# Gated cross-attention and routed FFN on one core: scores of two steps, and gate and up of two chunks, back to back on TensorE, with another preparation and another step table

## The chip, the core and the metric

The kernel runs on 1 core of one Trainium2 chip. The metric is device microseconds of one execution. A core has a matrix engine (TensorE, PE in the profile; its weight loads are shown apart as PEld), VectorE (DVE), ScalarE (ACT), GpSimd (POOL) and SyncE (SP), which here mostly issues DMA transfers. Each engine works through its own program in order; they wait for each other by semaphores. Operands lie in SBUF, and TensorE writes its products to PSUM banks.

## What is computed

The reference, cut to what matters (4 batches of 512 tokens, width 128, 16 heads of 8, context of 77 tokens, 8 experts of 64, 2 chosen):

```python
# attention: q from layernorm(x), k and v from the context
sim = einsum('bhqd,bhkd->bhqk', q, k) / sqrt(8)
sim = where(mask, finfo.min, sim)
out = einsum('bhqk,bhkd->bhqd', softmax(sim), v)
x = x + tanh(g_xattn) * (out @ W_O + b_O)
# FFN on y = layernorm(x)
logits = y @ Wr + expert_bias
top_v, top_i = top_k(logits, 2)          # rw = softmax(top_v) at top_i
h = silu(gate) * up                       # of each expert, 128 -> 64
out = sum_e rw[e] * (h_e @ Wd[e]) + (silu(y @ Sg) * (y @ Su)) @ Sd
x = x + tanh(g_ffn) * out
```

## The kernel before

Three stages follow each other: a preparation, 40 attention steps and 20 FFN chunks; two more turns end the work (`LAG = 2`). The 16 heads are 4 groups of 4. Each engine has one block of code that first does its part of the preparation and then runs a loop `for now in range(CHUNKS + FFN)`.

**Preparation.** TensorE transposes the normalised rows of batch 0 (`t1`, l.1057; ScalarE copies them out as XNT, l.597), multiplies the masked context with its mixing matrix (`first_context`, l.1067; `context`, l.1075), computes keys (`keys_k`, l.1090, and their bias row, l.1095) and query products of the four groups (`first_queries`, l.1084). Queries and keys are held as a high part and a remainder: ScalarE writes the high part (l.626 for queries, l.638 for keys), VectorE the remainder (l.786, l.797), and ScalarE spreads the keys by head with a mask, KX (`kx`, l.646). Then 12 units of row maxima are computed for batch 0: products on TensorE (l.1115) into three PSUM banks that are used in turn (`dring`), maxima on VectorE (`maximum`, l.814). `split_max` (l.821, 822) and `max_rows` (l.1123, 829 on VectorE, 696 on ScalarE) put them back into the query operand QX, so that the scores come out with their maximum taken off. Only then does the first score start. VectorE also applies the LN of batches 0 and 1 (`ln1_apply`, l.771). `spin` (l.1045) is a product of the identity with itself whose result nobody reads; it stands at several places to keep TensorE at work, 52 times.

**Attention steps.** A step is one chunk of scores (`scores`, l.1133) with the exponential on ScalarE (`exp`, l.655). Ten steps (`CH`) make a batch. There are two score banks (`sring`), so score n waits until exp n−2 has read its bank. When all scores of a lump of heads are there, `weigh` (l.1149) multiplies probabilities and values, four 32-column tiles at a time. Between them stands the work for later batches: maxima, queries, keys, values (`keys_vr`, l.1103), and for earlier ones: `project` (l.1159), transposes for the FFN (`t2`, l.1165), router logits (l.1175, 1176; VectorE writes their operand X2L, l.868), the picks of experts on VectorE, routing weights on GpSimd (l.496 to 507, ending with RHL). A query of a later batch goes the way TensorE (l.1062), ScalarE (`qh`, l.603), VectorE (`ql`), then 12 DMA transfers that SP issues one by one (`send_q`, l.379) into QX.

**FFN chunks.** A batch has five: four pairs of experts and the shared one. `gate_up` makes six products (`split_product`, l.1187: three for gate into `sring`, three for up into one of two `dring` banks), ScalarE takes silu (l.706), VectorE multiplies with up and the routing weights (l.974, HID), and `down` (l.1229) makes eight small products two turns later. The routing weights of a chunk are spread by a product of RWT and SELE (l.1204); VectorE multiplies it into AR (l.969). There is one bank for it, so the next such product waits until AR was made. RWT comes from RHL by a transposition on TensorE (`routing_rows`, l.1182).

**What sets the order.** A table written by hand, `STEP` (l.99 to 131), gives for each kind of work and each batch the step of the loop in which every engine does it (`due`); `MAX_RUN` says how many units of maxima each step takes (`max_due`), and `drain_order` derives the sequence in which the `dring` banks are used. TensorE's loop reads, cut to its head:

```python
for now in range(CHUNKS + FFN + LAG):
    ...
    if now < CHUNKS:
        ...
        scores(now)
    elif now < CHUNKS + FFN:
        ...
        gate_up(now - CHUNKS)
    for b, n in max_due(now):
        ...
```

## Time and profile before

| | us |
|---|---|
| three runs | 158.19, 158.22, 158.5 |
| median | 158.22 |
| the profiled execution | 158.17 |
| its span on the core | 156.4 |
| around the span | 1.77 |
| PE busy in the span | 147.2 (94%) |
| PEld busy | 104.8 (67%) |
| DVE busy | 110.7 (71%) |
| ACT busy | 75.9 (49%) |
| POOL busy | 48.8 (31%) |
| first score starts | 30.36 |

The table's first lines are whole executions; the rest is of the one profiled execution, whose times start at the span's start. A busy share is a mean over the three stages. The rows further below are read like this: start and duration in us, engine, line of the kernel, operation, what it writes and reads, shape, and in brackets the idle time of the engine ahead of it with what ended it.

### The profile page before, as it was taken

The page shows a single profiled execution, that of the slowest core. Times are in us where ns is not written, and L with a number is a line of the kernel's source. Part 1 is how long each engine was busy: PE and PEld are TensorE (multiplying, and loading weights), DVE is VectorE, ACT ScalarE, POOL GpSimd, SP SyncE. Part 2 cuts the span into 40 slices and gives each one's busy share as a digit, 9 for nine tenths or more (in the row PEclk, how much of TensorE's full clock was granted, in tenths as well). Part 3 has the DMA queues.
Part 4 walks back from the last instruction along what each step waited for, and adds up shares of the span by engine and source line. Part 5 has one row for each costly group of instructions (what it writes and reads, how often), then busy time and mean ns, then how long its engine had stood idle before and what let it go on. Part 6 is the DMA issues. An engine that isn't in the chain of part 4 may idle for free.

```text
span 156.4 us, 2743 instructions
## 1 busy us (share of the span) xinstructions
PE 147.2 (94%) x932; PEld 104.8 (67%) x932; DVE 110.7 (71%) x310; ACT 75.9 (49%) x135; POOL 48.8 (31%) x90
## 2 busy tenths in 40 slices
PE   5999999899999999989996999999999999999992
PEld 5964979786544657544542263368988898978892
DVE  1747599888996587978895166368888878765652
ACT  3338944674599667572737665372221332131310
POOL 7078100337504970304642003520284003500000
PEclk9999999999999999999999999999999999999999
DMA  3685002420043003400000750000840100100012
GB/s 109 166 226 145 13 0 52 101 50 6 4 105 92 0 6 84 101 17 0 6 0 4 170 98 4 0 0 4 192 81 2 67 0 2 52 19 0 0 69 67
DMA packets 9541, 8.27 MB, mean 53 GB/s; under 512 B 4291, under 2 KB 6455, under 8 KB 9527
## 3 DMA queue, kind: packets, MB, share of 16 engines
q1 hardware_dynamic: 8744, 7.85, 20.3%
q10 hardware_dynamic: 783, 0.25, 0.6%
q8 instruction: 7, 0.11, 0.3%
q14 instruction: 7, 0.06, 0.1%
HBM read 4.65 MB, written 1.08 MB: 37 GB/s over the span
## 4 chain that ended last, share of the span: by engine, by line
PE 78%; ACT 8%; DVE 8%; issue 2%; DMA 2%; DVEq 0%; ACTq 0%
PE acc L1149 12%; PE sring L1133 8%; PE dring L1187 8%; PE sring L1187 8%; PE dring L1115 6%; PE dring L1229 6%; PE acc L1229 4%; PE sring L1045 4%; PE post L1159 3%; PE dring L1103 3%; ACT QX L696 2%; ACT PROB L655 2%; DMA MASKT<-in_mask_BxS_bk 2%; PE dring L1095 2%; DVE MX L814 2%
## 5 line engine op out<-in xcount | busy, mean ns | idle before, releaser
L814 DVE TENSOR_REDUCE MX<-dring 128x6 f32<-128x462 f32 (+1 forms) x48 | 25.2, 577 | 5.6 <-PE dring L1115 5.5
L655 ACT ACTIVATE PROB<-sring 128x512 f32<-128x512 f32 (+1 forms) x40 | 22.9, 591 | 12.5 <-PE sring L1133 12.1
L706 ACT ACTIVATE XNT<-sring 128x512 f32<-128x512 f32 x20 | 11.8, 597 | 34.1 <-PE sring L1187 34.1
L1149 PE MATMUL acc<-PROB,VBD 128*32 128x512 f32 x192 | 25.0, 603 | 0.0
L1133 PE MATMUL sring<-QX,KX 128*128 128x512 f32 (+1 forms) x48 | 20.4, 469 | 2.9 <-ACT QX L696 2.0
L1133 PEld LDWEIGHTS sring<-QX,KX 128*128 128x128 f32 (+1 forms) x48 | 8.1, 186 | 21.4 <-issue 12.1
L1115 PE MATMUL dring<-KX,QX 96*128 96x308 f32 (+1 forms) x80 | 16.7, 314 | 0.7 <-DVE KS L797 0.3
L1115 PEld LDWEIGHTS dring<-KX,QX 96*128 96x128 f32 x80 | 12.8, 191 | 3.0 <-DVE MX L814 1.5
L496 POOL TENSOR_TENSOR EX<-EULER,DM 128x4 f32<-128x4 f32 x4 | 4.5, 1133 | 32.5 <-DVE DM L897 32.5
L974 DVE TENSOR_TENSOR PROB<-AR,dring 128x512 f32<-128x512 f32 x16 | 11.0, 686 | 0.6
L1229 PE MATMUL dring<-WDG,PROB 128*128 128x128 f32 x80 | 10.6, 276 | 0.0
L1229 PEld LDWEIGHTS dring<-WDG,PROB 128*128 128x128 f32 x80 | 10.2, 192 | 0.6
L448 POOL TENSOR_SCALAR VE<-MV 128x4 f32<-128x4 f32 x6 | 1.4, 240 | 28.8 <-DVE MV L757 28.7
L969 DVE TENSOR_TENSOR AR<-XNT,acc 128x512 f32<-128x512 f32 x8 | 5.5, 688 | 5.8 <-PE acc L1204 4.7
L1187 PE MATMUL sring<-X2H,WGUH 128*128 128x512 f32 x20 | 9.5, 475 | 0.0
L487 POOL TENSOR_TENSOR VBD<-BD,VER 128x640 f32<-128x640 f32 x4 | 5.1, 1264 | 14.1 <-ACT VER L621 11.8
L646 ACT ACTIVATE KX<-KS,MK 96x308 fp32r<-96x308 f32 x16 | 8.1, 544 | 1.2 <-DVE KS L797 1.2
L1229 PE MATMUL acc<-WDG,PROB 128*128 128x128 f32 x60 | 8.4, 276 | 0.0
L1187 PE MATMUL dring<-X2H,WGUH 128*128 128x512 f32 x20 | 8.1, 405 | 0.2 <-DVE PROB L974 0.2
L1045 PE MATMUL acc<-ID 128*128 128x128 f32 x34 | 6.8, 394 | 1.6 <-POOL ID L437 1.6
L1229 PEld LDWEIGHTS acc<-WDG,PROB 128*128 128x128 f32 x60 | 7.9, 191 | 0.5
L1149 PEld LDWEIGHTS acc<-PROB,VBD 128*32 128x32 f32 x192 | 4.1, 108 | 5.9 <-issue 4.3
(178 smaller groups left out, 308.7 us busy)
## 6 DMA issues: line engine op xcount, KB each, us to landing
QX<-rw_dram SPq DMA_DIRECT2D x4, 512.0 KB, 5.9
QX<-QH SPq DMA_DIRECT2D x24, 64.0 KB, 2.0
X<-in_x SPq DMA_DIRECT2D x4, 256.0 KB, 3.2
QX<-QL SPq DMA_DIRECT2D x12, 64.0 KB, 2.0
out<-XN SPq DMA_DIRECT2D x3, 256.0 KB, 2.0
WGU<-in_L_ffn_Wg SPq DMA_DIRECT2D x1, 256.0 KB, 4.3
WGU<-in_L_ffn_Wu SPq DMA_DIRECT2D x1, 256.0 KB, 4.3
WD<-in_L_ffn_Wd SPq DMA_DIRECT2D x1, 256.0 KB, 2.8
```

The costliest lines, as they stand in the source:

```text
L646: act.activation(KX[0:KR, b % QB].rearrange("p (g c) -> p g c", g=G)[:, :, LK * h:LK * h + LK], KS[:, b % 2].bitcast(F32), ACT.Copy, scale ...
L655: act.activation(PROB[0:rows, n % PR], sring[n % 2][0:rows, :], ACT.Exp, scale=DH ** -0.5).then_inc(exp_ready, 1)
L706: act.activation(SL[:, n % 2], sring[n % 2][:], ACT.Silu).then_inc(silu_ready, 1)
L814: v.tensor_reduce(MX[:, b, t, h0:h1], bank[:, 0:(h1 - h0) * LK].rearrange("p (h k) -> p h k", k=LK), AX.X, ALU.max).then_inc(drained, 1)
L969: v.tensor_tensor(AR[:, n % 2], SL[:, n % 2], rw_bank[:], ALU.mult).then_inc(ar_ready, 1)
L974: v.tensor_tensor(HID[:, hid_slot(n)], AR[:, n % 2], bank[:], ALU.mult).then_inc(drained, 1)
L1045: pe.matmul(bank[:, 0:P], ID[:], ID[:], start=True, stop=True)
L1115: last = pe.matmul(bank[:, LK * (h - h0):LK * (end - h0)], QX[0:KR, b % QB, g, P * t:P * t + P], KX[0:KR, b % QB, at:at + LK * (end - h)], ...
L1133: last = pe.matmul(sring[n % 2][0:rows, :], KX[:, b % QB, at:at + rows], QX[:, b % QB, g], start=(k == 0), stop=(k == len(parts) - 1))
L1149: pe.matmul(bank[GR * k:GR * k + GR, :], VBD[0:rows, b % QB, c, half, at:at + GR], PROB[0:rows, (CH * b + i) % PR], start=(part == 0), sto ...
L1187: last = pe.matmul(bank[:], wt[:, w, at], xt[:, b], start=(k == 0), stop=(k == 2))
L1229: last = pe.matmul(bank[:, D * t:D * t + D], HID[:, hid_slot(n), P * t:P * t + P], WDG[:, c], start=(k == 0 and t in first), stop=(k == FC ...
```

## The change

It has four parts.

1. *Score pairs.* At even steps TensorE takes the scores of this step and of the next one back to back; odd steps have none. The waits for a batch's maxima rows and indicator go along (`score_step`).
2. *Gate and up pairs.* At even FFN chunks `gate_up` of two chunks is issued back to back, and the downs come after them.
3. *Preparation.* The bias row of the keys is issued first (`key_bias`, now ahead of the key products in every batch). The query product of group 0 comes right behind the transposes, then the keys, then groups 1 and 2; group 3 after the third unit of maxima. VectorE writes the KX of group 0 itself (`first_keys`), so that the first four units wait for that alone; ScalarE writes groups 1 to 3. The selection constants (TILE, SELE0, SELE, SEL) are made at the very start on VectorE, the applies of batch 0 are dealt out between the operations on the mask, the copy of the mask (INV) and the four applies of batch 1 move to ScalarE. `context(0)` stands ahead of unit 4, `t1(1)` ahead of unit 6, `q(1)` ahead of unit 9, `context(1)` behind unit 11; its copies on ScalarE move behind exp(1). The maxima rows of batch 0 are copied in two halves of two groups each, and scores 0 and 1 wait for the first half only. GpSimd clears the padding of KX after the mixing. `spin` stands 28 times.
4. *Table.* `STEP` and `MAX_RUN` move much of the other work by a step or two; routing transpositions now fall on odd FFN chunks.

```diff
-MAX_RUN = [[], [0, 3, 4, 5, 0], [0, 3, 3, 3, 0, 2, 1], [1, 3, 3, 2, 1, 0, 2]]
+MAX_RUN = [[], [0, 3, 4, 5, 0], [0, 3, 3, 2, 0, 2, 2], [2, 2, 3, 2, 1, 1, 1]]
...
-    "mt": [None, 7, 18, 28],
+    "mt": [None, 6, 18, 27],
...
-    "rt": [28, 41, 46, 54],
+    "rt": [28, 41, 49, 53],
...
+assert all(at < CHUNKS or (at - CHUNKS) % 2 for at in STEP["rt"])
...
+            xnt(0)
             first_context()
-            xnt(0)
-            keys_high(0)
             act.wait_ge(d_bq, 48)
             first_queries(0)
+            keys_high(0)
+            first_rstd(1)
+            first_queries(1)
             kx(0)
-            first_rstd(1)
-            for g in range(1, G):
-                first_queries(g)
+            first_queries(2)
+            first_queries(3)
+            act.wait_ge(shift_ready, 1)
+            for t in range(NT):
+                act.activation(XN[:, 1, t], X[:, 1, t], ACT.Identity, scale=RS1[:, 1, t:t + 1], bias=SHIFT[:, t:t + 1]).then_inc(xn1_ready, 1)
             context(0)
...
+                if now == 1:
+                    context(1)
...
+            def first_keys():
+
+                v.wait_ge(prep, PREP_MK)
+                v.wait_ge(drained, DRAIN[("k", 0)] + 1)
+                v.tensor_tensor(KX[0:KR, 0, 0:GK].rearrange("p (h k) -> p h k", h=HG), KS[:, 0, 0].bitcast(F32).unsqueeze(1).to_broadcast([KR, HG, LK]),
+                                MK[:].unsqueeze(2).to_broadcast([KR, HG, LK]), ALU.mult).then_inc(kx0_ready, 1)
...
+            def score_step(n):
+
+                if n == 0:
+                    pe.wait_ge(ql_ready, 1)
+                    pe.wait_ge(rows0_ready, NT)
+                if n == 2:
+                    pe.wait_ge(drained, DRAIN[("mt", 0)] + 1)
+                    pe.wait_ge(m_ready, ROWS_DONE[0])
...
+                scores(n)
...
                 if now < CHUNKS:
-                    if now == 0:
-                        pe.wait_ge(ql_ready, 1)
...
-                    scores(now)
+                    if now % 2 == 0:
+                        score_step(now)
+                        score_step(now + 1)
                 elif now < CHUNKS + FFN:
                     if now == CHUNKS:
                         pe.wait_ge(wffn_ready, 4)
-                    gate_up(now - CHUNKS)
+                    if (now - CHUNKS) % 2 == 0:
+                        gate_up(now - CHUNKS)
+                        gate_up(now - CHUNKS + 1)
```

TensorE in the preparation, from the transposes of batch 0 (XN) to the first products for maxima (dring from KX and QX). Before:

```order
L1067 MATMUL post<-AI,CTX 128x77
L1057 MATMUL acc<-ID,XN 128x128 x4
L1045 MATMUL dring<-ID 128x128 x2
L1090 MATMUL dring<-CTK,WKX 96x77 x4
L1095 MATMUL dring<-GSEL,BK 96x308
L1084 MATMUL sring<-XNT,PROB 96x512 x2
L1084 MATMUL acc<-XNT,PROB 96x512 x2
L1075 MATMUL post<-AI,CTX 128x154 x2
L1045 MATMUL dring<-ID 128x128 x5
L1115 MATMUL dring<-KX,QX 128x308
```

The same place in the changed kernel:

```order
L1145 MATMUL dring<-GSEL,BK 96x308
L1111 MATMUL acc<-ID,XN 128x128 x4
L1096 MATMUL dring<-ID 128x128 x2
L1121 MATMUL post<-AI,CTX 128x77
L1138 MATMUL sring<-XNT,PROB 96x512
L1151 MATMUL dring<-CTK,WKX 96x77 x4
L1138 MATMUL sring<-XNT,PROB 96x512
L1138 MATMUL acc<-XNT,PROB 96x512
L1173 MATMUL dring<-KX,QX 128x308 x3
```

The bias row stands ahead of the transposes, one query product ahead of the keys, and three query products instead of four, a context and five dummies less, ahead of the first maximum.

TensorE in the attention steps of batch 3, around the maxima rows (dring from ID and MHL), the transposition of routing weights (RHL) and the transposes for the FFN (post from ID and XN); l.1133 is a score, l.1149 a weighing. Before:

```order
L1133 MATMUL sring<-QX,KX 104x512
L1133 MATMUL sring<-QX,KX 128x512 x2
L1123 MATMUL dring<-ID,MHL 128x128
L1182 MATMUL dring<-ID,RHL 128x128
L1133 MATMUL sring<-QX,KX 128x512 x2
L1149 MATMUL acc<-PROB,VBD 32x512 x4
L1133 MATMUL sring<-QX,KX 128x512
L1165 MATMUL post<-ID,XN 128x128 x4
L1149 MATMUL acc<-PROB,VBD 32x512 x4
L1133 MATMUL sring<-QX,KX 128x512
L1149 MATMUL acc<-PROB,VBD 32x512 x4
```

The same place in the changed kernel, with scores at l.1191 and weighings at l.1222:

```order
L1191 MATMUL sring<-QX,KX 128x512
L1191 MATMUL sring<-QX,KX 104x512
L1222 MATMUL acc<-PROB,VBD 32x512 x4
L1181 MATMUL dring<-ID,MHL 128x128
L1191 MATMUL sring<-QX,KX 128x512 x4
L1255 MATMUL dring<-ID,RHL 128x128
L1222 MATMUL acc<-PROB,VBD 32x512 x4
L1191 MATMUL sring<-QX,KX 128x512 x2
L1238 MATMUL post<-ID,XN 128x128 x4
L1222 MATMUL acc<-PROB,VBD 32x512 x8
L1191 MATMUL sring<-QX,KX 128x512 x2
```

Scores stand in twos, two weighings stand side by side (x8), and the maxima rows and the transposition stand apart from each other, alone beside a weighing (a score chunk whose heads lie in two groups takes two products).

TensorE in the FFN: sring takes a gate, dring an up (three products each), acc the routing weights. Before:

```order
L1204 MATMUL acc<-RWT,SELE 128x512
L1229 MATMUL dring<-WDG,PROB 128x128 x4
L1187 MATMUL sring<-X2H,WGUH 128x512
L1187 MATMUL sring<-X2L,WGUH 128x512
L1187 MATMUL sring<-X2H,WGUL 128x512
L1187 MATMUL dring<-X2H,WGUH 128x512
L1187 MATMUL dring<-X2L,WGUH 128x512
L1187 MATMUL dring<-X2H,WGUL 128x512
L1204 MATMUL acc<-RWT,SELE 128x512
L1229 MATMUL dring<-WDG,PROB 128x128 x4
```

A stretch of the changed kernel's FFN:

```order
L1277 MATMUL acc<-RWT,SELE 128x512
L1260 MATMUL sring<-X2H,WGUH 128x512
L1260 MATMUL sring<-X2L,WGUH 128x512
L1260 MATMUL sring<-X2H,WGUL 128x512
L1260 MATMUL dring<-X2H,WGUH 128x512
L1260 MATMUL dring<-X2L,WGUH 128x512
L1260 MATMUL dring<-X2H,WGUL 128x512
L1277 MATMUL acc<-RWT,SELE 128x512
L1302 MATMUL dring<-WDG,PROB 128x128 x8
```

Two gates and ups with their routing products stand together, and two downs (x8) behind them.

## Rows read from the trace of the kernel before

**Rows 1.** Windows by stage: us, then busy (count) PE, PEld, DVE, ACT, POOL, clock, DMA.
```profile
0.00:30.36 30.36, 27.67 (x173) 23.49 (x174) 20.29 (x61) 16.73 (x32) 11.35 (x34) 1.00 0.40 102
30.36:100.80 70.44, 67.06 (x436) 36.00 (x436) 51.67 (x161) 44.15 (x79) 26.09 (x32) 1.00 0.19 43
100.80:153.20 52.40, 52.04 (x325) 45.10 (x322) 37.89 (x87) 15.01 (x25) 11.32 (x25) 1.00 0.14 36
```

**Rows 2.** The page's chain that ended last, shares of the span by engine.
```profile
PE 78%; ACT 8%; DVE 8%; issue 2%; DMA 2%; DVEq 0%; ACTq 0%
```

**Rows 3.** Timeline of the preparation: start, duration, engine, line, operation.
```profile
8.02 1.50 DVE L771 TENSOR_SCALAR XN<-X,MV,RS 128x128 f32<-128x128 f32 x4
...
10.19 0.82 PE L1090 MATMUL dring<-CTK,WKX 128*96 128x77 f32 x8
...
11.63 1.96 PE L1084 MATMUL sring<-XNT,PROB 128*96 128x512 f32 x4
11.74 0.42 ACT L638 ACTIVATE KS<-dring 96x308 fp32r<-96x308 f32 x1 [1.20 <-PE dring L1095]
12.26 0.47 DVE L797 TENSOR_TENSOR KS<-dring,KS 32x308 fp32r<-32x308 f32 x1 [2.74 <-ACT KS L638]
...
12.83 0.68 ACT L626 ACTIVATE QX<-sring,BQX 96x512 fp32r<-96x512 f32 x1 [0.67 <-PE sring L1084]
...
14.08 0.75 DVE L786 SCALAR_TENSOR_TENSOR QX<-sring,BQX,QX 32x512 fp32r<-32x512 f32 x1
...
16.70 0.39 PE L1115 MATMUL dring<-KX,QX 96*128 96x308 f32 x1
...
20.22 1.11 DVE L771 TENSOR_SCALAR XN<-X,MV,RS 128x128 f32<-128x128 f32 x4
...
27.51 0.56 ACT L615 ACTIVATE CTV<-post 128x462 f32<-128x462 f32 x1 [1.95 <-PE post L1079]
...
28.84 1.42 DVE L829 CAST QX<-dring 32x512 fp32r<-32x512 f32 x2 [0.57 <-PE dring L1123]
```

**Rows 4.** Weight loads of the dummy product: least/median/most ns, first to last start.
```profile
L1045 PEld LDWEIGHTS sring<-ID x56: 187/192/193, 16.8 to 29.3; 128*128 128x128 f32 x56
L1045 PEld LDWEIGHTS acc<-ID x34: 191/333/334, 1.6 to 8.0; 128*128 128x128 f32 x34
```

**Rows 5.** Timeline of TensorE's weight loads in the attention steps.
```profile
69.72 0.19 PEld L1133 LDWEIGHTS sring<-QX,KX 128*128 128x128 f32 x1 [1.25 <-issue]
...
85.52 0.19 PEld L1133 LDWEIGHTS sring<-QX,KX 128*128 128x128 f32 x1 [2.29 <-issue]
...
99.40 0.13 PEld L1149 LDWEIGHTS acc<-PROB,VBD 128*32 128x32 f32 x4 [0.30 <-issue]
```

**Rows 6.** The chain in order of time: a lone score, then a weighing.
```profile
87.46 0.43 PE sring L1133
87.89 0.99 PE acc L1149 x8
```

**Rows 7.** Timeline of the way of batch 2's query to its first maxima.
```profile
41.10 0.69 ACT L603 ACTIVATE QH<-post,BQ 128x512 fp32r<-128x512 f32 x1 [1.65 <-PE post L1062]
...
46.80 2.49 SPq L379 DMA_DIRECT2D QX<-QL  x4
...
51.07 0.82 PEld L1115 LDWEIGHTS dring<-KX,QX 96*128 96x128 f32 x5
```

**Rows 8.** Timeline of the routing of batch 3 in the FFN.
```profile
127.01 0.19 PEld L1175 LDWEIGHTS post<-WRX,X2H 128*128 128x128 f32 x1
...
128.02 0.97 PEld L1229 LDWEIGHTS acc<-WDG,PROB 128*128 128x128 f32 x8
...
131.35 0.69 DVE L969 TENSOR_TENSOR AR<-XNT,acc 128x512 f32<-128x512 f32 x1
...
135.47 0.25 POOL L507 TENSOR_TENSOR RHL<-RW,RHL 128x32 f32<-128x32 f32 x1
```

**Rows 9.** The chain in order of time: the three products of a gate.
```profile
108.38 0.69 PE sring L1187 x3
```

More of the change, by code:

```diff
@@ L697, in max_rows, with first_rows @@
                                dring[ring_bank(DRAIN[("mt", b)])][MR * t:MR * t + MR, 0:P].unsqueeze(1).to_broadcast([MR, G, P]), ACT.Copy).then_inc(m_ready, 1)
+            def first_rows(pair, t):
+                groups = slice(2 * pair, 2 * pair + 2)
+                return act.activation(QX[KR:KR + MR, 0, groups, P * t:P * t + P],
+                                      dring[ring_bank(DRAIN[("mt", 0)])][MR * t:MR * t + MR, 0:P].unsqueeze(1).to_broadcast([MR, 2, P]), ACT.Copy)
+            act.wait_ge(filled, DRAIN[("mt", 0)] + 1)
             for t in range(ROWS[0]):
-                max_rows(0, t)
+                first_rows(0, t).then_inc(rows0_ready, 1)
+            for t in range(ROWS[0]):
+                first_rows(1, t).then_inc(m_ready, 1)
             def silu(n):
@@ L941, in _ @@
             split_max(0)
-            max_rows(0)
-            v.tensor_reduce(TILE[:], ID[:].rearrange("p (t r) -> p t r", t=NT), AX.X, ALU.add).then_inc(prep, 1)
-            v.tensor_reduce(SELE0[:], ID[:].rearrange("p (t j e) -> p e t j", t=NT, j=4)[:, :, :, 0:2], AX.XY, ALU.add).then_inc(prep, 1)
-            v.wait_ge(prep, PREP_SELE0)
-            v.tensor_copy(SELE[:], SELE0[:].unsqueeze(2).to_broadcast([P, E, FE])).then_inc(prep, 1)
+            bank = full(("mt", 0))
+            for pair in range(2):
+                groups = slice(2 * pair, 2 * pair + 2)
+                for t in range(ROWS[0], NT):
+                    last = v.tensor_copy(QX[KR:KR + MR, 0, groups, P * t:P * t + P], bank[MR * t:MR * t + MR, 0:P].unsqueeze(1).to_broadcast([MR, 2, P]))
+                    if pair == 0:
+                        last.then_inc(rows0_ready, 1)
+                    elif t < NT - 1:
+                        mark(last)
+            last.then_inc(drained, 1)
             v.wait_ge(const_ready, CONST_BD)
@@ L1248, in _ @@
[L1248 to L1260 removed]
+            first_queries(0)
@@ new lines, in _ @@
+            keys_k(0)
+            first_queries(1)
+            first_queries(2)
+            pe.wait_ge(kx0_ready, 1)
+            pe.wait_ge(q0l_ready, 1)
+            for n in range(3 * NT):
+                if n == 3:
+                    first_queries(3)
+                if n == NT:
+                    pe.wait_ge(mix_ready, 1)
+                    context(0)
+                    spin(sring[0], 4)
+                    pe.wait_ge(kx_ready, HG)
+                    pe.wait_ge(q0l_ready, 3)
+                if n == 6:
+                    spin(sring[1], 3)
+                    t1(1)
+                    spin(sring[1], 0)
+                if n == 8:
+                    pe.wait_ge(q0l_ready, 4)
+                if n == 9:
+                    q(1)
+                if n >= 9:
@@ L1261, in _ @@
                     spin(sring[1], 1)
-                if n == 5:
-                    t1(1)
-                if n == 7:
-                    q(1)
                 maximum(0, n)
-            pe.wait_ge(mix_ready, B - 1)
-            pe.wait_ge(prep, PREP_SEL)
-            context(1)
+                if n == CTX_AT:
+                    pe.wait_ge(mix_ready, B - 1)
+                    pe.wait_ge(prep, PREP_SEL)
+                    context(1)
+            spin(sring[1], 1)
+            max_rows(0)
```

180 lines of the change are left out of this document (94 added, 86 removed).

## The prediction, made before the changed kernel had run

> **What bounds the kernel now.** I read the windows by stage first [rows 1], then the chain of waits [rows 2], then the timeline where the change lies. The reader is to see in [rows 1] (first pair of numbers: the stage, and TensorE's busy time in it) three different limits. From the first score at 30.36 to the last weighing near 100.80, TensorE is busy 67.06 of 70.44 us, so 3.38 are idle: there it is the bound, nearly without holes. In the FFN it is busy 52.04 of 52.40. In the preparation it is busy 27.67 of 30.36, but much of that is the dummy product of l.1045: 56 loads for it stand between 16.8 and 29.3 [rows 4]. There the end is set by a chain that runs over all engines. [Rows 2] agree: TensorE holds 78% of the chain, ScalarE and VectorE 8% each. So a change can win the holes (3.38), TensorE work that goes, or length of the preparation; moving work of VectorE or ScalarE in the loop wins nothing by itself.
>
> **The change part by part.** The sum stands against the profiled execution, 158.17 (span 156.4 and 1.77 around it); the median of the runs is 0.05 more.
>
> *Preparation.* (a) The LN applies of batch 0 end at 9.52 [rows 3] because they stand behind the whole mask chain; now they are dealt out between its operations. Bounds: 0, and their own 1.50. I take 0.9, since the mask data come at their old time and the last apply still stands behind most of the chain. (b) The path from the transposed rows to the first maximum. Before, TensorE does keys (0.82), bias row, then two pairs of query products, the first pair 1.96 at 11.63, then a context and five dummies, and the first maximum is at 16.70 [rows 3]. Now the bias row is early, one query product (half of 1.96, 0.98) comes first, then the keys 0.82. The copies after that are known: 0.68 on ScalarE for the query, 0.75 on VectorE for its remainder, 0.42 and 0.47 for the keys [rows 3]. The new `first_keys` on VectorE is in no row; its nearest is the key remainder on 0.47 at a third of the partitions and as many columns, the farthest the query remainder, 0.75; I take 0.47 and keep 0.75. With applies at 8.6, transposes and XNT copy as before (1.0 behind that), query product to 10.7, keys to 11.5, ScalarE's key copy to 11.9, VectorE's remainder to 12.5 and `first_keys` to 13.1, and 0.1 for each of four hand-overs: first maximum at about 13.55, 3.15 earlier. (c) The run of twelve maxima is paced by VectorE; it lasts from 16.70 to 28.27 (28.84 less the 0.57 of idleness before it) = 11.57, and loses the four applies of batch 1, 1.11 [rows 3], which go to ScalarE. The query product of unit 3, the query of batch 1 and the two contexts now stand between units; I give 0.7 for waits on those: 11.2, ending at 24.75. (d) From there to the first score is 2.09, of which 1.42 are the copies of the maxima [rows 3]; now half the copies hold scores 0 and 1: 0.71 less, giving 1.4. First score at 26.3 instead of 30.36: **−4.05**. Bounds: −1.5 (only (c) and half of (d)) and −5.0.
>
> Here a row and a rule can be set against each other. The applies took 1.50 while GpSimd worked beside them and 1.11 at 20.22 [rows 3], when GpSimd did nothing. The Trainium skill (SBUF — State Buffer, "SBUF: two separate sides") says that a VectorE instruction with two SBUF inputs and a GpSimd instruction that reads SBUF exclude each other for the whole instruction. The two rows agree with it, and by it `first_keys` (two SBUF inputs, GpSimd mixing the contexts beside it) could be held up by one GpSimd instruction; the sum then would be some tenths smaller, which lies inside the bounds of (b).
>
> *Opening steps.* The four copies of `context(1)` leave the preparation and come after exp(1) on ScalarE, first of them the 0.56 at 27.51 [rows 3]; the others are smaller, some 1.05 in all. The dummies in front of `max_rows` leave with them. Behind them on ScalarE stand the key copies of batch 1, which its maxima wait for. And the query of batch 2 goes through twelve transfers that SP issues: from 41.10 (its copy, 0.69) over the last issue at 49.29 (46.80 + 2.49) to the maxima at 51.07 [rows 7], a fixed way of 9.3 that the new table does not shorten, while everything before it now starts 4 us earlier. Bounds: 0, and 3.0 (the lead that I count there, 4.05, down to 1.05). I take a quarter to a third: **+1.15**.
>
> *Rest of the attention loop.* The holes are what can go. The longest is the 2.29 before the load of a score at 85.52, the next 1.25 at 69.72 [rows 5]. A load behind a weighing comes late anyway, since the weighing lasts 0.99 [rows 6] and its own loads are soon over; less some 0.84 for that, 1.45 and 0.41 are real waits; the first is for the maxima of batch 3, whose copies the table now orders a step earlier (a step is 70.44/40 = 1.76, more than 1.45). The rest of the 3.38, about 1.5, lies in five or more smaller holes. I let 2.7 go and 0.7 remain (a half of the small ones), and two weighings that now stand side by side save one entry, 0.30 before a weighing's first load at 99.40 [rows 5]: **−3.0**. Bounds: −1.0 (the longest hole gone, half filled by a new one) and −4.2.
>
> *The pairs themselves.* A score alone between weighings costs 0.43, and the weighing behind it 0.99 for eight [rows 6], 0.86 for eight in the long row of weighings (0.13 + 0.30 for four at 99.40 [rows 5]). A stream of products without a break is 0.23 each (0.69 for three gate products [rows 9]). So a second score behind a first would cost 0.23 where a lone one costs 0.43. But the order of the changed kernel shows that where a lone score stood beside a maximum, a projection or logits, these now stand alone between weighings in its place, and pay the entry instead. I take **0** and leave the saving as a rival.
>
> The Trainium skill speaks against any saving (TensorE: Matmul & The Clock Gate, "Part 3: Packing small matmuls"): it says that a weight load runs beside a product in flight only where their row groups differ. Scores use all 128 rows, so by that each would pay its load in the open. The 0.23 of the gate products, which use all rows too [rows 9], do not show that, so the row decides and the sum does not change.
>
> *FFN.* A chunk is six products of 0.23 and eight small ones, in any order; to put two gates and ups together takes away none of them. But the downs come later and routing stands between. Before, from the first load of logits(3) at 127.01 to the sum of chunk 11, AR, ready at 132.04 it is 5.03 us, and 8.71 to the end of RHL on GpSimd at 135.72 [rows 8]. Now between those logits and the next routing product stand the logits (1.01, from 127.01 to 128.02), two downs (0.97 each [rows 8]) and one gate and up (2 × 0.69): 4.3, so with a hand-over TensorE is about 0.8 early. The transposition of RHL, moved up one chunk, has the other gate and up (1.38), two routing products (0.23 each) and a down more before it, 4.3 + 0.8 + 1.38 + 0.46 + 0.97 = 7.9 against 8.71, again with a hand-over 0.9 to 1.0 early. What idles there now, 52.40 − 52.04 = 0.36 [rows 1], may go: 0.8 + 1.0 − 0.36 = **+1.45**. Bounds 0 and +2.5.
>
> *Tail*: unchanged, 0. Sum: −4.05 + 1.15 − 3.0 + 1.45 = −4.45, so 153.7 profiled and **153.8** in the median.
>
> **The rivals.** *B, the lead is handed back*: the opening steps cost their 3.0, not 1.15, because the twelve issues or ScalarE's copies arrive last; for it speaks the fixed 9.3 [rows 7], against it that holes of that kind were short so far. 153.8 + 1.85 = 155.6. *C, pairs save*: 15 further second scores at 0.43 − 0.23 = 0.20 [rows 6, 9] are 3.0: 150.8. Against it speaks that the entry goes to the neighbour. *E, the change does not do what it says*: the second score of a pair needs the other bank, thus exp of the step before, and where ScalarE has key and context copies (0.56 [rows 3]) ahead of it the pair is torn: five pairs × 0.6 = 3.0, 156.8. *A, slower*: 24 dummies go that kept TensorE busy. In [rows 4] their loads took 333 ns (median) up to 8.0 and 192 after 16.8, 1.73 times, the lower and the higher of its two levels (1.2 and 2.4 GHz; the granted column reads 1.00 all along [rows 1], so only the loads tell). If it stays low, every us of TensorE's work on the path costs 0.73 more: 1.8 for the first query and keys, some 3 in the run of maxima (VectorE paces the rest), and then each step of the loop, 1.76. The gain of 4.45 is used up after 4.45/0.73 = 6.1 us, that is in the first step of the loop; if it lasts five steps, 0.73 × (4.8 + 8.8) = +9.9, 163.7. Against it: TensorE still has its ten first dummies and real work close behind.
>
> **How the numbers follow.** Forecast 153.8: 0.47. B 0.17, C 0.15, E 0.11, A 0.07; the remaining 0.03 is that gains and losses cancel. About 0.3 us (0.2%) is what a measurement of this kernel tells from no change; faster 0.90, same 0.03, slower 0.07. The forecast's own bounds run from 151.5 to 156.5; with B, all of E but its tail and the nearer part of C, 150.2 to 157.0 holds about 0.85 of the cases.
>
> **What would show it.** In the new profile: the first score at 26.3 (between 25.4 and 28.9), the first maximum near 13.6, spin loads at 192 from 9 us on; if these are 333, it is A. The attention stage 70.44 − 1.85 = 68.6 long; its TensorE busy time unchanged to 0.5 speaks against C, a fall of 2 or more for it. The 2.29 before a score of batch 3 gone; a wait of a second score for exp would be E, of a maximum of batch 1 or 2 for keys or queries would be B. The FFN stage 53.85 long with two waits of about 1 around the routing of batch 3. It is wrong where the loop's holes come back at other places in the same sum.

## The result: 1% faster, about a third of what was forecast

The changed kernel takes 157.02 us in the median of 20 executions (155.77 to 158.32), the kernel before 158.34 beside it; the ratio is 0.9902 (95% interval 0.9879 to 0.9924). It is that of the mean times, without the longest execution of the changed kernel (clock 0.978). That is faster, as forecast, but by 1.3 us and not by 4.4, and just above the range (150.2 to 157.0). Single executions lie 2.5 us apart; those of the kernel before agree within 0.4 but for one. In 8 of the 20 the mean granted TensorE clock is below 0.995 (156.7 to 158.3 us); the other 12 take 155.8 to 157.4. The profiled one took 156.21 (span 154.4) at a clock of 1.000, so 2.0 less than its counterpart.

The windows by stage of the changed kernel, to set beside [rows 1] (columns as there):

```profile
0.00:25.12 25.12, 22.02 (x125) 17.31 (x126) 19.12 (x60) 17.66 (x35) 10.37 (x35) 1.00 0.46 116
25.12:97.09 71.97, 67.70 (x437) 35.70 (x437) 50.36 (x156) 45.44 (x84) 27.12 (x32) 1.00 0.19 44
97.09:151.40 54.31, 52.70 (x327) 45.69 (x323) 38.68 (x92) 14.93 (x25) 11.81 (x26) 1.00 0.14 35
```

| stage | before | forecast | after | moved by |
|---|---|---|---|---|
| to the first score | 30.36 | 26.3 | 25.12 | −5.24 (forecast −4.05) |
| attention, to the first gate | 70.44 | 68.6 | 71.97 | +1.53 (forecast −1.85) |
| FFN, to the start of the last downs | 52.22 | 53.7 | 53.94 | +1.72 (forecast +1.45) |

Preparation and FFN came out a little more than forecast, each in its direction. The profiled execution missed its forecast by 2.5 us (156.21 against 153.7): the attention steps came out 3.4 longer than forecast, and the preparation made up 1.2 of that. That the median lies 0.8 above the profiled execution is a second thing, which the forecast had only as the rival on the clock.

Four rows of the waits of TensorE (engine, what it did and the line, what it waited for, us in total, times, longest) name the new places:

```profile
PE dring L1173 <- issue: 2.5, 3, 1.1
...
PE sring L1191 <- ACT QX L713: 0.8, 1, 0.8
PE dring L1255 <- POOL RHL L517: 0.7, 1, 0.7
PE acc L1277 <- DVE AR L1020: 0.6, 1, 0.6
```

The last two are the FFN's waits that the prediction had put at 1.0 and 0.8. The first is new. In the timeline of TensorE (as [rows 3]) it is mainly the first maxima of batches 2 and 3; the third row is what has become of the hole of 2.29 in [rows 5], and the fourth is the same place in the kernel before, by its product instead of its load:

```profile
47.65 0.89 PE L1173 MATMUL dring<-KX,QX 96*128 96x308 f32 x5 [1.06 <-issue]
...
64.62 0.59 PE L1173 MATMUL dring<-KX,QX 96*128 96x308 f32 x3 [1.08 <-issue]
...
81.97 0.92 PE L1191 MATMUL sring<-QX,KX 128*128 128x512 f32 x2 [0.81 <-ACT QX L713]
```

```profile
85.56 0.47 PE L1133 MATMUL sring<-QX,KX 128*128 128x512 f32 x1 [1.41 <-ACT QX L696]
```

So the hole went down from 1.41 us of idle TensorE to 0.81, and two holes of 1.1 came in its place, where before there was none. The profile names nothing that they wait for (`issue`); but the last transfers of the two queries [rows 7] land at 47.6 and 64.5, just ahead of them, so these are what they wait for. The rows of these transfers for batch 3 (shortest, median and longest issue in ns, first to last start; then issue to landing in us), first of the kernel before:

```profile
L379 SPq DMA_DIRECT2D QX<-QH x8: 508/591/594, 58.4 to 62.7; - x8
L379 SPq DMA_DIRECT2D QX<-QL x4: 588/590/592, 63.4 to 65.3; - x4
DMA to landing us min/median/max: 2.0/2.0/2.0
```

and of the changed kernel (from 58.5 on, so that two of the eight QH stand in it):

```profile
L384 SPq DMA_DIRECT2D QX<-QL x4: 588/592/1709, 59.5 to 62.6; - x4
L384 SPq DMA_DIRECT2D QX<-QH x2: 590/590/591, 58.3 to 58.9; - x2
DMA to landing us min/median/max: 2.0/2.2/3.2
```

One issue took 1.71 instead of 0.59 us, one landing 3.2 instead of 2.0; for batch 2 no issue took more than 0.59, and the longest landing 3.4. The DMA view of the changed kernel from 60 to 61 us shows what else was in the queues (packets, MB, share of 16 engines):

```profile
q1 hardware_dynamic: 73, 0.12, 52.0%
q8 instruction: 1, 0.02, 8.2%
```

One packet of instructions, 0.02 MB, holds one of the 16 DMA engines for 8.2% of 16 us, 1.3 us. There are seven such packets in the execution; in steps of 1 us the DMA view finds them at 19, 45, 60, 80, 101, 121 and 141, in the kernel before at 17, 35, 57, 77, 94, 116 and 138. Here 45 and 60 lie in the transfers of batches 2 (37.3 to 47.6) and 3 (54.6 to 64.5); before, 35 and 57 lay ahead of both (41.8 to 50.7, 58.4 to 67.3). That became the theory: the earlier start and the removed dummies moved the transfers onto the fetches. The Trainium skill (Runtime: NRT & Kernel Launch, "Instruction fetch mechanics") says that an engine's sequencer fetches its program in blocks of 16 KiB by a DMA queue of its own, at a cost that is mostly hidden. The size agrees with the 0.02 MB; that the cost is hidden does not hold for another queue's transfer, which here came 1.1 us late.

### The profile page after: what moved, and what is told of

Its sections match the earlier page's. It is cut to its first block, busy times and chain, and to the rows that moved or that the text cites. A ratio compares the mean times of both kernels' runs of the same rounds, so it can differ in the third digit from the quotient of the medians.

```text
span 154.4 us, 2650 instructions
## 1 busy us (share of the span) xinstructions
PE 142.7 (92%) x884; PEld 98.7 (64%) x884; DVE 108.9 (70%) x308; ACT 78.0 (51%) x142; POOL 49.3 (32%) x92
## 3 DMA queue, kind: packets, MB, share of 16 engines
HBM read 4.65 MB, written 1.08 MB: 37 GB/s over the span
## 4 chain that ended last, share of the span: by engine, by line
PE 70%; DVE 13%; ACT 7%; issue 5%; POOL 3%; POOLq 0%; DVEq 0%; ACTq 0%
PE acc L1222 13%; PE dring L1260 7%; PE sring L1260 7%; PE sring L1191 6%; PE dring L1302 5%; PE dring L1173 5%; DVE MX L849 4%; PE acc L1302 3%; PE acc L1096 3%; PE post L1232 3%; PE dring L1161 2%; PE dring L1145 2%; PE dring L1151 2%; ACT PROB L669 2%; ACT QX L713 2%
## 5 line engine op out<-in xcount | busy, mean ns | idle before, releaser
L849 DVE TENSOR_REDUCE MX<-dring 128x6 f32<-128x462 f32 (+1 forms) x48 | 25.3, 578 | 5.4 <-PE dring L1173 5.0
L1173 PE MATMUL dring<-KX,QX 96*128 96x308 f32 (+1 forms) x80 | 17.3, 324 | 3.6 <-issue 2.5
L1173 PEld LDWEIGHTS dring<-KX,QX 96*128 96x128 f32 x80 | 12.0, 189 | 11.1 <-DVE MX L849 4.4
L1191 PE MATMUL sring<-QX,KX 128*128 128x512 f32 (+1 forms) x48 | 17.4, 444 | 1.5 <-ACT QX L713 0.8
L1191 PEld LDWEIGHTS sring<-QX,KX 128*128 128x128 f32 (+1 forms) x48 | 7.4, 187 | 12.8 <-issue 8.6
L1260 PE MATMUL sring<-X2H,WGUH 128*128 128x512 f32 x20 | 8.8, 439 | 0.0
L660 ACT ACTIVATE KX<-KS,MK 96x308 fp32r<-96x308 f32 (+1 forms) x16 | 7.9, 532 | 0.7 <-DVE KS L825 0.6
L1260 PE MATMUL dring<-X2H,WGUL 128*128 128x512 f32 x20 | 7.9, 397 | 0.0
L1260 PE MATMUL sring<-X2H,WGUL 128*128 128x512 f32 x20 | 7.9, 396 | 0.0
```

Of the source, the lines that this page charges most:

```text
L660: act.activation(KX[0:KR, b % QB].rearrange("p (g c) -> p g c", g=G)[:, first:, LK * h:LK * h + LK], KS[:, b % 2, first:].bitcast(F32), AC ...
L849: v.tensor_reduce(MX[:, b, t, h0:h1], bank[:, 0:(h1 - h0) * LK].rearrange("p (h k) -> p h k", k=LK), AX.X, ALU.max).then_inc(drained, 1)
L1173: last = pe.matmul(bank[:, LK * (h - h0):LK * (end - h0)], QX[0:KR, b % QB, g, P * t:P * t + P], KX[0:KR, b % QB, at:at + LK * (end - h)], ...
L1191: last = pe.matmul(sring[n % 2][0:rows, :], KX[:, b % QB, at:at + rows], QX[:, b % QB, g], start=(k == 0), stop=(k == len(parts) - 1))
L1260: last = pe.matmul(bank[:], wt[:, w, at], xt[:, b], start=(k == 0), stop=(k == 2))
```

## The experiments

The ratios are to the kernel before of the same job, whose median was 158.31 in the first job, 158.18 in the second and 158.84 and 158.86 in the last two; so the ratio decides, not the time. Stages and waits are of the one profiled execution of each kernel.

**The preparation alone** (preparation of the changed kernel; table, scores, gates and ups of before):

```diff
-                    if now % 2 == 0:
-                        score_step(now)
-                        score_step(now + 1)
+                    score_step(now)
...
-                    if (now - CHUNKS) % 2 == 0:
-                        gate_up(now - CHUNKS)
-                        gate_up(now - CHUNKS + 1)
+                    gate_up(now - CHUNKS)
```

with `STEP` and `MAX_RUN` of the kernel before.

> The new preparation with the step table, the single scores and the single gates and ups of the kernel before. Theory: the preparation's gain (first score 30.36 -> 25.1, 5.2 us) is kept to the end, since that loop and FFN showed no large wait on what is now earlier: about 153 us, first score near 25. Rival (the opening steps hand it back: VectorE's maxima of batch 1 and the transfers of the queries are paced by themselves): 155 or more, with a wait of about 1 us or more before maxima of batch 1 or 2. Second rival (the fewer dummy products let TensorE's clock sag in some executions): the times of single runs spread over 1.5 us or more, as those of the changed kernel do (155.8 to 158.3), where those of before spread over 0.3.

Measured: 154.28 us (153.53 to 155.14), ratio 0.9745 (0.9709 to 0.978), between the theory and its rival. First score at 25.34, first gate at 96.79. So the lead of 5.0 shrinks to 4.0 over the attention steps and then nearly stays (3.9 at the end): of the whole change this part alone wins 4.0 us, and the rest takes most of it back. Its transfers meet packets too (43 and 60 us), at the price of a wait of 0.54. The runs do spread over 1.6, so the second rival has something as well.

**The loop alone** (preparation of before; new table, score pairs, gate and up pairs):

> The preparation of before with the new step table, score pairs and gate-and-up pairs. Theory: the loop without the early start loses the two waits for query transfers only partly, and the FFN costs its 1.7 more: 159 to 161 us, first score at 30.4, times of single runs close together. Rival (dummies do not matter, the pairs make the spread): runs spread over 1.5 us. Second rival (the loop itself is faster than before and only the lead was eaten): below 158.2.

Measured: 159.19 us (158.9 to 161.29), ratio 1.0048 (1.0034 to 1.0062). Its edit is the reverse of the one above, in the kernel before. The attention stage takes 69.89 (before 70.44) and the FFN 53.61 (before 52.22). So new table and pairs win 0.55 in the attention steps, where the forecast had 3.0, and lose 1.4 in the FFN. Its packets stand at 38 and 57, ahead of both transfers (42.7 to 51.6 and 58.9 to 67.8), no landing takes more than 2.1, and no wait stands before the first maxima of batches 2 and 3: the table alone does not open the two holes. Preparation (−4.0) and loop (+0.8) would make −3.2; together they made −1.3. The missing 1.9 arises only where both are in, which fits transfers that moved onto fetches.

**Single gates and ups** with the new table:

```diff
-                    if (now - CHUNKS) % 2 == 0:
-                        gate_up(now - CHUNKS)
-                        gate_up(now - CHUNKS + 1)
+                    gate_up(now - CHUNKS)
```

> The changed kernel with gate and up of one chunk at a time, table unchanged. Theory: the waits for AR (0.62 before the routing product at 129.99) and for RHL (0.67 at 133.68) come from the pairing; the FFN gets 1.2 to 1.7 shorter, about 155.5 us in the median. Rival (the table's earlier routing transposition makes them): the RHL wait stays, at most 0.7 shorter.

Measured: 157.47 us (156.13 to 158.2), ratio 0.9938 (0.9912 to 0.9964): no gain, neither by the theory nor by its rival. Its rows show why. The waits for AR and RHL are gone, others stand there:

```profile
101.13 0.66 PE L1238 MATMUL post<-ID,XN 128*128 128x128 f32 x4 [0.90 <-DVE XN L898]
104.82 0.51 PE L1260 MATMUL dring<-X2H,WGUH 128*128 128x512 f32 x1 [0.82 <-DVE PROB L1025]
...
121.76 0.66 PE L1238 MATMUL post<-ID,XN 128*128 128x128 f32 x4 [0.34 <-DVE XN L898]
```

The new table is made for pairs (its transposes t2 come a step earlier); without them these wait for the LN. From the first gate to the last downs it is 54.48 here, 53.94 with the pairs and 52.22 before. So the new table costs this time without the pairs too; what the pairs would cost under the table of before was not run.

This profiled execution (158.16 us, clock 0.989) shows the clock. Windows of it, columns as in [rows 1]:

```profile
62.00:64.00 2.00, 1.54 (x9) 0.83 (x7) 1.85 (x6) 1.94 (x4) 0.00 (x0) 1.00 0.30 66
64.00:66.00 2.00, 1.43 (x15) 1.45 (x19) 1.59 (x3) 1.93 (x4) 0.00 (x0) 1.00 0.02 4
66.00:68.00 2.00, 2.00 (x10) 0.81 (x11) 1.56 (x9) 0.07 (x2) 0.00 (x0) 0.65 0.00 0
68.00:70.00 2.00, 2.00 (x12) 0.83 (x11) 1.04 (x3) 0.59 (x1) 0.00 (x0) 0.50 0.00 0
70.00:71.00 1.00, 1.00 (x12) 0.52 (x5) 0.84 (x5) 0.17 (x1) 0.00 (x0) 0.99 0.00 0
```

TensorE was busy 2.97 of 4.00 us from 62 to 66, with the hole of 1.02 before the first maxima of batch 3 in it; then the granted clock is 0.50, its lower level of 1.2 GHz, until 70. The weighings' rows of eight that take 1.06 elsewhere take 1.31 and 1.52 there; the attention stage takes 73.29, 1.3 more than that of the changed kernel. In the profiled execution of the changed kernel the same stretch was followed by 1.00:

```profile
62.00:64.00 2.00, 1.54 (x9) 0.84 (x7) 1.85 (x6) 1.93 (x4) 0.00 (x0) 1.00 0.29 64
64.00:66.00 2.00, 1.38 (x15) 1.39 (x16) 1.54 (x3) 1.93 (x4) 0.00 (x0) 1.00 0.03 6
66.00:68.00 2.00, 2.00 (x14) 0.91 (x13) 1.62 (x9) 0.58 (x2) 0.00 (x0) 1.00 0.00 0
```

The profiled executions of the single scores and of the longer stream (both below) show the same fall, 3.4 us at 0.50, behind their holes of 0.79 and 1.02 at the same place. So of the four profiled executions with a hole of 0.79 to 1.08 before the first maxima of batch 3, three show a fall soon behind it, and of the ten without such a hole none shows a fall in the loop. The fall follows such a hole, but not in each execution.

**Single scores** with the new table:

```diff
-                    if now % 2 == 0:
-                        score_step(now)
-                        score_step(now + 1)
+                    score_step(now)
```

> The changed kernel with one score a step, table unchanged. Theory (a pair saves on scores what its neighbours pay): the occupied time of scores goes from 14.9 back to about 16.3 and that of maxima and of max rows falls by 0.7 to 1.0; the time moves by less than 0.7 us. Rival (pairs save in full): 1.5 to 3 us slower. Other rival (pairs are what makes the first maxima of batches 2 and 3 come before their queries): the two waits of about 1.1 us go and it is 1 to 2 us faster.

Measured: 156.28 us (155.57 to 159.15), ratio 0.9848 (0.9826 to 0.987). Not slower, rather faster, but the two waits for queries stand (1.25 and 0.79 in the profiled execution), so the other rival is not the reason. This profiled execution had the fall of the clock described above. Inconclusive on what a pair is worth; that is tried again below, without these waits.

**A longer instruction stream.** 96 satisfied waits on TensorE, nothing else:

```diff
                 maximum(0, n)
+                for _ in range(8):
+                    pe.wait_ge(const_ready, CONST_ID)
```

> The changed kernel with 96 more semaphore waits on TensorE, all long satisfied, spread over the run of maxima of batch 0 (8 behind each unit). They do no work; they lengthen TensorE's instruction stream, so that a later instruction lies further on in it. Theory: an instruction fetch (one packet on queue q8 at 45 and at 60 us in the changed kernel) lies in the twelve transfers of a query and holds one of them up by 1.1 us (issue 1.7 instead of 0.59 us, or landing 3.4 instead of 2.0). With the stream longer the fetches come some 6 us earlier, beside the transfers or in the earlier ones, and the waits before the first maxima of batch 2 and 3 (1.06 and 1.08) shrink by 0.5 or more each; one to two us faster, single runs closer together. Rival (the transfers are simply late by their own way, the packet is a coincidence): both waits stay at about 1 us with issues of 0.59 and landings of 2.0.

Measured: 156.68 us (155.62 to 158.62), ratio 0.9883 (0.9853 to 0.9912). The theory's gain of one to two us did not come: against 0.9902 this is no difference. The first score of the profiled execution stands at 27.2, 2.1 later, 0.7 of it by the waits (13.26 from the first maximum to the first score, 12.52 in the changed kernel) and the rest because the clock was at 0.50 from 9 to 12 us. The packets come at 36 and 61 instead of 45 and 60. The one at 36 now lies ahead of the transfers of batch 2 (issues from 39.4 to 46.9): all its issues at 0.59, all landings at 2.0, and no wait before its maxima. The one at 61 still lies in those of batch 3: one issue of 1.65, a wait of 1.02. So lengthening TensorE's program alone moves a packet by 9 us, and where the packet goes, the delay goes. Only TensorE's program was changed, so it is all but certain that these packets carry its instructions. That they delay the transfers, all traces bear out. The 14 kernels have 28 such rows of twelve transfers, for batches 2 and 3. In 20 of them a packet starts between the first issue and the last landing, and each of the 20 has an issue of 1.06 to 1.84 us or a landing of 2.6 to 3.6. In the other 8 no issue is above 0.60 and no landing above 2.11.

**The same in the preparation alone:**

> The new preparation with the table and loop of before (154.28 us, packets at 43 and 60 us, one issue of 1.82 in the transfers of batch 2), with the same 96 satisfied waits on TensorE. Theory: its transfers are hit less and the wait of 0.54 before the maxima of batch 2 goes, 153.5 or a little more. Rival: no change beyond 0.3, or slower by the time that the waits themselves take.

Measured: 154.07 us (153.96 to 155.48), ratio 0.9761 (0.9729 to 0.9792), against 0.9745 without: no difference that can be told. The packets moved alike (36 and 61), and the wait of 0.54 went, but from the first maximum to the first score it is now 13.13 instead of 12.51: the satisfied waits cost as much.

**The dummies back**, 52 instead of 28:

```diff
-            spin(acc[1], 10)
+            spin(acc[1], 17)
...
-                    spin(sring[0], 4)
+                    spin(sring[0], 10)
...
-                    spin(sring[1], 3)
+                    spin(sring[1], 6)
...
-                    spin(sring[1], 1)
+                    spin(sring[1], 2)
                 maximum(0, n)
...
-            spin(sring[1], 1)
+            spin(sring[1], 6)
             max_rows(0)
```

> The changed kernel with 24 more dummy products at the places where it has some (52 in all, as before). Rival of the prediction, that dummies keep the clock up: single runs come close together (within 0.5 us) and the median falls to about 155.5. Theory: the clock falls in the loop, after a thin stretch around 62 to 66 us, so dummies in the preparation do not change it; the low start ends at another moment in each execution. Their 24 x 0.14 us lie partly in idle time: slower or as the changed kernel (156.5 to 158.5), still spread over 1.5 us; but 96 more instructions shift the fetches too, so a gain of 1 together with fetches that moved would belong to those.

Measured: 157.89 us (157.4 to 158.64), ratio 0.9989 (0.9971 to 1.0006). First score at 28.57, 3.45 later, but the attention stage takes 70.18 instead of 71.97. The packets stand at 36, 53 and 77, none of them in the transfers of batches 2 and 3:

```profile
L384 SPq DMA_DIRECT2D QX<-QH x8: 508/590/592, 56.9 to 61.2; - x8
L384 SPq DMA_DIRECT2D QX<-QL x4: 589/590/592, 61.8 to 63.7; - x4
DMA to landing us min/median/max: 1.9/2.0/2.0
```

No wait for a query is left, and the clock is 0.999 or 1.000 in all 11 executions. So 1.8 of the 3.45 us that the dummies cost came back in the loop. The transfers of batch 2 start 12.2 us behind the first score here as in the changed kernel, so it is the packets that moved against them. The theory's words, "still spread", hold for the time (1.2) and not for the clock. Whether the clock stayed up because of the dummies or because the holes had gone, this run cannot tell.

**First maxima a step later:**

```diff
-MAX_RUN = [[], [0, 3, 4, 5, 0], [0, 3, 3, 2, 0, 2, 2], [2, 2, 3, 2, 1, 1, 1]]
+MAX_RUN = [[], [0, 3, 4, 5, 0], [0, 0, 4, 3, 1, 2, 2], [0, 2, 3, 2, 3, 1, 1]]
```

> The changed kernel with the first maxima of batch 2 and of batch 3 a step later in the table (MAX_RUN and nothing else). Theory: the two waits of about 1.1 us for the query's transfers go, the stretch before 66 us is no longer thin, the granted clock stays at 1.00 in all executions: 1.5 to 2.5 us faster than the changed kernel, 154.5 to 155.5, with single runs closer together, unless the maxima rows then come late (a wait before the first score of batch 3 that grows beyond 0.8). Rival (the waits are not what costs: VectorE's pace is): the waits go and the time stays within 0.7.

Measured: 155.44 us (155.17 to 156.75), ratio 0.9855 (0.9817 to 0.9893). Both waits are gone although both transfers are hit by a packet again (issues of 1.67 and 1.52): with a step of room it does not matter. By the ratio it gains 0.5% over the changed kernel (0.9902), and the two intervals overlap. The attention stage of the profiled execution is 1.0 us shorter (70.96): the two holes went, and a wait of 0.37 came before the first scores of batch 2. Only 1 of 5 executions has a clock below 0.995, against 8 of 20, which is too few to tell.

**What a pair of scores is worth**, on that kernel:

> The kernel with the later first maxima (155.44 us) and single scores: the worth of the score pairs without a wait for queries beside it. Theory of the prediction (a lone score's entry goes to the neighbour): occupied time of scores 1.4 higher, of maxima, maxima rows and the rest as much lower, 155.0 to 155.9. Rival (pairs save about 1.5 when nothing waits): 156.5 to 157.2. Other rival (pairs cost, since the second score waits for exp): 154.5 or less.

Measured: 156.45 us (155.44 to 159.5), ratio 0.9839 (0.9809 to 0.987) against 0.9855: no difference, as the theory had it. The edit is that of the single scores. Where the time of the attention stage goes, worked out from TensorE's timeline (start of a row to the start of the next, less the idle time before that; only idle times above 0.15 us count as such):

| | stage | idle | scores | maxima | weighings | rest |
|---|---|---|---|---|---|---|
| before | 70.44 | 3.11 | 16.33 | 9.70 | 23.75 | 17.55 |
| preparation alone | 71.45 | 3.85 | 16.54 | 9.80 | 23.70 | 17.56 |
| loop alone | 69.89 | 2.01 | 14.80 | 11.06 | 23.60 | 18.42 |
| the changed kernel | 71.97 | 3.70 | 14.86 | 11.40 | 23.60 | 18.41 |
| first maxima later | 70.96 | 2.81 | 14.85 | 11.56 | 23.39 | 18.35 |
| the same, single scores | 71.20 | 2.44 | 16.69 | 10.69 | 23.63 | 17.75 |

Pairs save 1.84 us on the scores (last two rows), and 0.87 of it is paid by the maxima, 0.60 by the rest and 0.37 by idle time; the weighings give 0.24 back. The neighbours do pay the entry.

**The FFN of before** on that kernel (single gates and ups, and the table's rows of batches 2 and 3 from `residual` to `rt` as before, of which three):

```diff
-    "t2": [17, 30, 40, 48],
+    "t2": [17, 30, 41, 49],
...
-    "logits": [19, 33, 43, 50],
+    "logits": [19, 33, 42, 50],
...
-    "rt": [28, 41, 49, 53],
+    "rt": [28, 41, 46, 54],
```

> The kernel with the later first maxima (155.44 us), and in it the FFN of before: gate and up of one chunk at a time, and the table's rows from residual to routing transposition (t2, logits, picks, rt and so on) of batches 2 and 3 as before. Theory: the FFN's loss (57.3 against 55.6 us from the first gate to the end, with waits of 0.62 for AR and 0.67 for RHL) comes from pairs and table together, since single gates with the new table did not win it back; now it goes: 1.3 to 1.8 less, 153.6 to 154.1. Rival (the FFN is longer because it starts with work left over from the attention steps): less than 0.6 won.

Measured: 155.33 us (154.33 to 155.94), ratio 0.9781 (0.9755 to 0.9807) against 0.9855: 0.7%, about 1.2 us. From the first gate to the last downs it is 52.34 instead of 53.96. So the FFN's pairs with their table cost 1.6, and the waits for AR and RHL, which are gone here, are in that.

**Thirteen dummies at the start**, with the loop of before and then with the last kernel:

```diff
-            spin(acc[1], 10)
+            spin(acc[1], 13)
```

> The new preparation with the loop of before (154.28 us) and 13 instead of 10 dummies at the start. In the profiled executions with 10, the lower clock level lasted from 5.3 to about 11 us and moved the first score from 25.1 to 26.6; with 17 it ended by 8 in each of three. Theory (a gap-free start lets the level rise sooner): the late executions vanish, single runs within 0.6, median 153.7 to 154.1. Rival (the moment of the rise does not hang on the dummies): spread stays at 1.5, median 0.2 to 0.5 later, 154.4 to 154.8.

Measured: 153.95 us (153.47 to 154.55), ratio 0.9708 (0.9684 to 0.9732); the interval overlaps that with ten (0.9709 to 0.978), and single runs spread over 1.1, not 0.6. What was at stake shows in the loads of the dummies behind the transposes (ns least, median, most), first of the kernel with later first maxima, which has ten, then of this one:

```profile
L1096 PEld LDWEIGHTS dring<-ID x4: 333/333/337, 8.1 to 8.7; 128*128 128x128 f32 x4
```

```profile
L1095 PEld LDWEIGHTS dring<-ID x4: 192/192/245, 7.7 to 8.1; 128*128 128x128 f32 x4
```

With ten, five of the nine profiled executions were still at the lower level there, and their first score came at 26.5 to 26.9 (27.3 with the satisfied waits) instead of 25.1 to 25.3; in a sixth the level was higher there and fell again from 9 to 12. With 13 or 17, none of the five was. These are few, so it is likely and not proved that the dummies decide it.

> The kernel with later first maxima and the FFN of before, and 13 instead of 10 dummies at the start. Theory: its profiled execution had the late rise of the clock (first score 26.9); with 13 dummies the rise comes early as in the new preparation with the loop of before (25.2), so 1.0 to 1.5 less than the 155.33: ratio to before 0.968 to 0.973. Against the new preparation with the loop of before and 13 dummies (153.95, ratio 0.9708) it should be equal or up to 0.5 faster, since its attention stage is 70.99 against 71.45 us. Rival (the score pairs leave thin stretches in which the granted clock falls in some executions: 3 of the 6 had 0.989): no faster than 154.5, with clocks of 0.99 among the runs.

Measured: 154.41 us (154.22 to 154.5), ratio 0.9724 (0.9704 to 0.9744), clock 1.0 in all five. Its first score stands at 25.99 and not at 25.2: all 13 first dummies were still at the lower level (333 ns a load, up to 6.9 us) and end 0.6 later, which the theory did not count. As fast as the one before within the intervals, and both faster than the changed kernel and the kernel before. So the best that was run is the new preparation with 13 dummies, with the loop of before (no pairs) or with score pairs, later maxima and the FFN of before.

## Why the prediction was wrong

*Direction and preparation: right.* The first maximum stands at 12.60 (forecast 13.55), the run of maxima with its split ends at 23.50 (28.27 before) after 10.9 (forecast 11.2), and `first_keys` took 0.55, between its bounds, with a GpSimd instruction of 0.48 beside it from 11.89. These rows of the changed kernel's timeline answer to [rows 3]:

```profile
7.24 0.34 DVE L799 TENSOR_SCALAR XN<-X,MV,RS 128x128 f32<-128x128 f32 x1
...
11.99 0.55 DVE L831 TENSOR_TENSOR KX<-KS,MK 96x308 fp32r<-96x308 f32 x1
...
12.60 0.70 PE L1173 MATMUL dring<-KX,QX 96*128 96x308 f32 x3 [0.39 <-DVE KX L831]
...
23.27 0.23 DVE L857 SCALAR_TENSOR_TENSOR MHL<-MX,MHL 128x64 fp32r<-128x64 f32 x1
...
23.98 1.80 DVE L992 CAST QX<-dring 32x256 fp32r<-32x256 f32 x4 [0.48 <-PE dring L1181]
```

The last apply ends at 7.58, 1.9 earlier and beyond the bound of 1.5, since the LN's statistics of batch 0 had moved too: they now stand ahead of the mask chain (4.02 instead of 5.48), which the prediction did not see. One term came out smaller: the halved copies were to save 0.71 and saved 0.47 (23.50 to 25.12 is 1.62, before 2.09), mostly because a copy of half the width takes more than half: four take 1.80 where two took 1.42 [rows 3]. The sum itself has a slip: 24.75 and 1.4 make 26.15, not 26.3.

*Opening steps, +1.15: right in size, half of it by luck.* The preparation alone hands back 1.0 of its lead, over the whole attention stage; but 0.54 of that is the wait that a packet made. With 13 dummies, where packets meet the transfers and make no wait, it hands back 0.36 (70.80 against 70.44), with a wait of 0.53 for the keys of batch 1 that the term had named.

*Rest of the attention loop, −3.0: this is the step that failed.* It let 2.7 of 3.38 us of holes go. Those above 0.15 us were 3.11. With the old preparation they shrank by 1.1, to 2.01, and the stage by 0.55 in all (scores −1.53, maxima that now stand alone +1.36, the rest +0.87). With the new preparation they grew to 3.70: one went down, and two of 1.1 opened at the first maxima of batches 2 and 3, where the queries' transfers met instruction packets. That makes the stage 2.08 longer than in the loop alone, 1.69 of it idle. The prediction knew that way and gave its length as fixed, from one row where every transfer landed after 2.0 us; so it put a wait there at nothing. And the table gives the maxima of batch 3 a step less room, which it did not count: with the table of before the same delay (issues of 1.77 and 1.84) makes no wait there. It was rival B's place, with a cause that B did not have.

*The pairs, 0: right* within what can be told, as the last two rows of the table show, and rival C fell: 1.84 saved, all paid elsewhere. That single scores with the table unchanged were even 0.5% faster (0.9848 against 0.9902) is not explained.

*FFN, +1.45: right* (+1.72), with the two waits named, and in part by luck: they came to 0.62 and 0.67 where 0.8 and 1.0 were counted, and 0.4 is work that takes longer (worked out as in the table above: the downs 0.9 more, gates and ups 0.6 less). The new table shares in the cause, since it costs without the pairs too.

*Rival A, the clock: right in kind, wrong in place and size.* It was to hold from the start through the first steps and cost 9.9. In the traces the lower level lasts at most some 5 us longer at the start, which costs 1.1 to 1.8 (first scores at 26.5 to 26.9), and comes back for 3.4 us after the hole of batch 3, which costs 1.3; both in some executions only. They are what the traces show for a median 0.8 above the profiled execution; that they are all of it is not shown. With the 24 dummies back the clock stayed up in all 11 executions, but there the holes had gone too, so the rival's cause is neither shown nor excluded.

*Rival E* had no part: TensorE waits for exp twice, 0.5 us in all.

Open: what decides in one execution whether the clock falls after the hole, whether 13 dummies always suffice, and what the gate and up pairs cost under the table of before. And the falls of the clock in runs without a profile (3 of 6 of the kernel with the FFN of before) have no place that a trace shows.

## What to carry to other kernels

A lead that a faster stage gives is kept only if the next stage's longest way, here query, twelve transfers, maxima, has room to spare; count that room in the new order, and give it more than the way takes in one clean trace. Work of equal kind put side by side saves its own entry and hands it to the neighbours; look at what now stands alone. A table that is tuned for an order belongs to it: half of such a change undone may win nothing.

## What the runs showed of the hardware

TensorE's own instruction fetch comes as one packet of 0.02 MB every 13 to 26 us, seven in an execution, and holds one DMA engine for 0.9 to 1.6 us. A transfer that meets it is issued or lands later, mostly by some 1.1 us (an issue of up to 1.84 instead of 0.59, a landing of up to 3.6 instead of 2.0, in 11 of the 14 kernels; in the other three no packet met the transfers of batches 2 and 3). Adding or removing instructions that do nothing moves these packets: 96 satisfied waits or 24 dummies on TensorE moved the second from 45 to 36 us. So dummies can change a time far behind their place.
